# The end of attention in a three-layer transformer kernel: the last unit's h, two fc1 tiles and a layer norm moved into the last turn, the last outputs into the head pass

## Chip, cores and metric

One core of a Trainium2 chip. The metric is the device time in microseconds of one execution of the whole program; before the change the median of three timed runs is 1887.84 us.

## The reference

The input x is [8, 256, 288] (batches, tokens, channels), with a conditioning vector per batch. A first layer rotates x by matrices made from the conditioning. Then come three transformer layers, all alike but for the MLP of the third:

```python
ada = silu(c) @ W_ada + b_ada                      # six vectors per batch
h = layer_norm(x) * (1 + scale_msa) + shift_msa
q, k, v = split(h @ W_qkv + b_qkv)                 # 16 heads of 18
o = softmax(q @ k.T * 18**-0.5) @ v
x = x + gate_msa * (o @ W_proj + b_proj)
h = layer_norm(x) * (1 + scale_mlp) + shift_mlp
x = x + gate_mlp * (gelu(h @ W1 + b1) @ W2 + b2)   # 288 -> 1152 -> 288
```

In the third layer the MLP is a mixture of four experts of this size; logits xf @ W_gate choose the two best per token, a softmax over the two weighs them, and the kernel computes all four and weighs them.

## The kernel before

**Precision.** Most products are made from a rounded part and a rest: a tile has a high part (_h, _r) and a low part (_l, _lo), and a product is high x high, high x low and low x high. `seven` (L1473) is such a product over the 288 channels: seven matmuls. ScalarE (ACT) writes the high part and a plain copy, VectorE (DVE) the difference.

**Attention.** A layer l has eight turns b, one per batch of 256 tokens, each with a `first_half` and a `second_half` on each of the three compute engines. The heads are handled in eight pairs. For a pair, `scores` (L1568) makes the row maxima's scores and `maximum` (L1072) reduces them; `maxima` (L1584) and `add_maxima` (L1079) put them into q; `pair_scores` (L1594) makes the exact scores in PSUM banks 2 and 3, `exponential` (L636) turns them to p_t, and `values` (L1610) multiplies two pairs by v into bank 6. There is one score buffer in PSUM, so pair p + 1 waits for the exponential of pair p. `half_out` (L652) copies bank 6 to o_pad; `output` (L1510) transposes it, `normalise` (L1043) divides to o_tok, `output_transpose` (L1519) and `output_transposed` (L622) make o_t, `project` (L1528) multiplies by W_proj, and `update` (L1051) adds the gated result to x. These steps for turn b are done in turn b + 1: output, output_transpose and project(b, 0) in its first half, project(b, 1) in its second.

Units are batches of normalised tokens. In the second half of turn b, `next_h` (L1624) transposes the unit b + 2 into banks 0 and 1 (`transposes`, L1488), ACT's `prepare` / `modulate` (L596) scales it in three pieces of two instructions, and DVE's `rests_of_h` (L1024) makes the low part in the next first half. Units 8 and 9 of a layer are the first two of its MLP. The transposes of unit 9 stand at the end of first_half(7), its modulate pieces between the exponentials of second_half(7), and its rests behind the loop (L1140). In turns before the last, the second half also holds qk, scores and v of the next turn between its pairs; in the last turn nothing of the kind is there.

**MLP.** Chunks of 512 tokens (two units); a pass n over a chunk has nine tiles m of 128 hidden columns. `fc1(n, m)` is seven matmuls of 512 columns into bank 2 + m % 2; ACT applies Gelu twice (mid_h, mid32), DVE makes mid_l (`rest_of_mid`, L1144), and `fc2(n, m)` is twelve matmuls of 288 columns into banks 4 to 7. TensorE's order is fc1 two tiles ahead of fc2. The first pass of a layer is the head pass. In it also stand the ends of turn 7: both outputs into banks 6 and 7 before fc1(0), output_transpose behind fc2(0), both projections behind fc2(1), update behind mid_l(3). DVE runs the whole layer norm of chunk 1 (L1249) behind mid_l(0), TensorE transposes its two units behind fc2(2) and fc2(4) (PREP_HEAD). In layer 2, `logits` stands behind fc2(5), and `expert_gates_begin` copies them out of bank 1 at m = 7.

**Order.** Every engine's order is written out by hand, and semaphores tie them together; each engine runs its own list in order. ScalarE changes its function table once at each change between Exp and Gelu. SyncE issues all loads in one list; the gate of turn 7 (gate_a) and b2 are issued behind update(6, 1).

## Time and profile before

| what | value |
|---|---|
| median of the timed runs | 1887.84 us (1887.1 to 1889.0, three) |
| the profiled execution | 1889.22 us |
| its span, first to last instruction | 1887.3 us |
| TensorE (PE) busy | 1724.9 us, 91% |
| VectorE (DVE) busy | 1186.9 us, 63% |
| ScalarE (ACT) busy | 793.0 us, 42% |
| mean granted clock of TensorE | 0.956 |

Busy is the time in which an engine had an instruction in work. The granted clock (PEclk) is the share of TensorE's full 2.4 GHz; in this trace it is 1.00 or 0.50 at any moment, and a value between stands for a stretch that holds both. A matmul's duration has its pipeline's tail in it, so the time that it takes of the engine is read from one start to the next. In a timeline, equal neighbours are merged (xcount), and the bracket at the end tells how long the engine idled before and whose work ended that.

### The profile page before, as it was taken

Reading aid. Unit: us, or ns where it says so; the run is one execution under the profiler, and the core shown is the slowest. Engines: PE = TensorE matmul, PEld = TensorE weight load, DVE = VectorE, ACT = ScalarE, POOL = GpSimd, SP = SyncE. Lnnn points to the kernel's source line nnn. Section 1 sums busy time; section 2 is a strip of 40 time slices with the busy share of each in tenths; the row PEclk is TensorE's granted clock in tenths of the full one; section 3 lists DMA queues with packets and bytes.
Section 4 is the critical chain, followed back from the end, with each engine's and each line's share of the span. In section 5 each row is a group of like instructions: output and inputs, shape, how many; then the busy total and the mean of one; then the engine's idle time right before and its main releaser. Section 6 shows DMA issues by size and latency. Waiting matters only on the chain. (4 is left out here: it accounts for less than half of the span.)

```text
span 1887.3 us, 32739 instructions
## 1 busy us (share of the span) xinstructions
PE 1724.9 (91%) x13313; PEld 1418.5 (75%) x13313; DVE 1186.9 (63%) x3411; ACT 793.0 (42%) x1357; POOL 20.3 (1%) x37
## 2 busy tenths in 40 slices
PE   8778977999989998999989998999989999999998
PEld 4457855777767986777759876777668999999997
DVE  6888855677755655777746655777744644645434
ACT  2000023555544544555545444555443444544432
POOL 0300000000000000000000000000000000000000
PEclk9999996999988997999979987999979999999999
DMA  5131000000001100010010000100012211131100
GB/s 147 35 71 50 1 1 1 10 21 23 4 6 37 40 16 1 14 32 8 8 38 21 20 17 1 30 17 11 5 42 70 67 42 51 42 104 54 48 7 26
DMA packets 36119, 58.46 MB, mean 31 GB/s; under 512 B 4517, under 2 KB 30448, under 8 KB 35970
## 3 DMA queue, kind: packets, MB, share of 16 engines
q1 hardware_dynamic: 35970, 56.38, 10.7%
q8 instruction: 105, 1.72, 0.4%
q14 instruction: 44, 0.36, 0.1%
HBM read 53.78 MB, written 2.53 MB: 30 GB/s over the span
## 5 line engine op out<-in xcount | busy, mean ns | idle before, releaser
L1147 DVE TENSOR_TENSOR mid_l<-mid,mid_h 128x512 fp32r<-128x512 f32 x216 | 148.7, 692 | 267.2 <-ACT mid L724 266.0
L1075 DVE TENSOR_REDUCE nmax<-ps 128x4 f32<-128x1024 f32 x192 | 235.1, 1224 | 100.4 <-PE ps L1580 99.6
L723 ACT ACTIVATE mid_h<-ps 128x512 fp32r<-128x512 f32 x216 | 129.7, 600 | 383.8 <-PE ps L1481 383.2
L642 ACT ACTIVATE p_t<-ps 128x1024 f32<-128x1024 f32 x192 | 196.9, 1026 | 170.9 <-PE ps L1606 170.8
L1729 PE MATMUL ps<-w_h,mid_h 128*128 128x288 f32 x864 | 257.4, 298 | 9.7 <-DVE mid_l L1147 7.2
L1729 PE MATMUL ps<-w_h,mid_l 128*128 128x288 f32 x864 | 256.9, 297 | 0.0
L1729 PE MATMUL ps<-w_l,mid_h 128*128 128x288 f32 x864 | 256.6, 297 | 0.0
L1729 PEld LDWEIGHTS ps<-w_h,mid_h 128*128 128x128 f32 x864 | 164.4, 190 | 21.0 <-DVE mid_l L1147 12.0
L1729 PEld LDWEIGHTS ps<-w_l,mid_h 128*128 128x128 f32 x864 | 164.3, 190 | 8.8
L1729 PEld LDWEIGHTS ps<-w_h,mid_l 128*128 128x128 f32 x864 | 163.9, 190 | 0.0
L1606 PE MATMUL ps<-q_r,k_r 32*128 32x256 f32 x768 | 131.8, 339 | 24.9 <-ACT p_t L642 22.5
L1481 PE MATMUL ps<-h_h,w_h 128*128 128x512 f32 x432 | 141.4, 409 | 0.0
L1481 PE MATMUL ps<-h_h,w_l 128*128 128x512 f32 x432 | 136.9, 399 | 0.0
L1481 PE MATMUL ps<-h_l,w_h 128*128 128x512 f32 x432 | 136.7, 398 | 0.0
L1619 PE MATMUL ps<-p_t,v_sb 128*32 128x256 f32 x1536 | 111.9, 412 | 23.9 <-ACT p_t L642 23.8
L1606 PEld LDWEIGHTS ps<-q_r,k_r 32*128 32x128 f32 x768 | 74.3, 190 | 75.9 <-issue 31.7
L724 ACT ACTIVATE mid<-ps 128x512 f32<-128x512 f32 x216 | 128.2, 594 | 0.0
L1580 PE MATMUL ps<-k_r,q_r 32*128 32x256 f32 x768 | 99.9, 339 | 12.9 <-DVE nmax L1075 10.5
L1606 PE MATMUL ps<-q_lo,k_r 32*128 32x256 f32 x768 | 110.8, 285 | 0.0
L1606 PE MATMUL ps<-q_r,k_lo 32*128 32x256 f32 x768 | 110.4, 283 | 0.0
L574 ACT ACTIVATE sc_small<-ps,sc_small 96x1 f32<-96x1 f32 x64 | 16.5, 257 | 213.2 <-PE ps L1301 213.2
L608 ACT ACTIVATE h<-ps,mod_t 128x256 f32<-128x256 f32 x144 | 80.7, 561 | 44.8 <-PE ps L1496 44.8
(284 smaller groups left out, 3425.7 us busy)
## 6 DMA issues: line engine op xcount, KB each, us to landing
stage<-in_L_cond_w_dram SPq DMA_DIRECT2D x36, 576.0 KB
stage<-in_L_cond_w_dram SPq DMA_DIRECT2D x36, 144.0 KB
gate_a<-mods_scratch SPq DMA_DIRECT2D x24, 144.0 KB, 3.5
gate<-mods_scratch SPq DMA_DIRECT2D x24, 144.0 KB, 4.0
x_sb<-in_x_dram SPq DMA_DIRECT2D x1, 2304.0 KB, 23.7
stage<-in_L_cond_W_fc_dram SPq DMA_DIRECT2D x4, 576.0 KB
out_dram<-x_sb SPq DMA_DIRECT2D x4, 576.0 KB, 3.6
w_nat<-in_L_cond_W_dram SPq DMA_DIRECT2D x4, 567.0 KB
```

What stands on the lines that cost most here:

```text
L574: act.activation(y0, ps[0:KC, 6, j:j + 1], ACT.Sqrt, bias=tiny, scale=1.0).then_inc(s["q_sq"], 1)
L608: last = act.activation(to, src, ACT.Identity, bias=mod_t[0:rows, l, 2 * phase, k, bass.ds(at_, 1)], scale=mod_t[0:rows, l, 2 * phase + 1, ...
L642: act.activation(p_t[:, n % PSLOTS, :, :, :], ps[:, EXACT:EXACT + 2, :].rearrange("p i (m t) -> p i m t", m=LT), ACT.Exp, scale=SCALE).the ...
L723: act.activation(mid_h[:, m % RING, :], ps[:, 2 + m % 2, :], ACT.Gelu_apprx_tanh)
L724: act.activation(mid32[:, m % RING, :], ps[:, 2 + m % 2, :], ACT.Gelu_apprx_tanh).then_inc(s["m_gelu"], 1)
L1075: V.tensor_reduce(nmax[:, :, 2 * p:2 * p + 2, ONE].rearrange("p l i -> p i l"), ps[:, MAXIMA:MAXIMA + 2, :].rearrange("p i (l t) -> p i l ...
L1147: V.tensor_tensor(mid_l[:, m % RING, :], mid32[:, m % RING, :], mid_h[:, m % RING, :], ALU.subtract).then_inc(s["m_lo"], 1)
L1481: ins = pe.matmul(out, x, y, start=first and i == 0, stop=last and i == len(terms) - 1)
L1580: last = pe.matmul(ps[:, MAXIMA + i, lt * T:(lt + 1) * T], q_r[r, g, lt * P:(lt + 1) * P], k_r[r, g, :], start=True, stop=True)
L1606: last = pe.matmul(ps[:, EXACT + i, m * T:(m + 1) * T], kk[r, g, m * P:(m + 1) * P], qq[r, g, :], start=(n == 0), stop=(n == 2))
L1619: last = pe.matmul(ps[r, OUT, (g % 2) * T:(g % 2 + 1) * T], v_sb[:, b % 2, m, g * HJ + j, :], p_t[:, (t * PAIRS + 2 * g + j // 2) % PSLOTS ...
L1729: last = pe.matmul(ps[:, 4 + i, 0:C], x[:, m % RING, cols], y[slot][:, m, :], start=(m == 0 and j == 0), stop=(m == FT - 1 and j == 2))
```

## The change

- The transposes of the last unit go from the end of first_half(7) to behind scores(7, 4), its modulate pieces from between exponentials 5 to 7 to behind exponentials 1 to 3. output_transpose(6) goes behind values(7, 1) and scores(7, 7), and waits for the modulate pieces (same banks).
- The rests of that unit, and the statistics, moments and Newton steps of chunk 1's layer norm go to the start of DVE's second_half(7); the layer norm's apply comes behind the loop, before normalise of turn 7.
- fc1(0) goes between pairs 4 and 5, fc1(1) between pair 7 and values(7, 3), fc1(2) ahead of the outputs of turn 7. fc1(0) and fc1(1) of a head pass write banks 0 and 1. project(6, 1) comes ahead of pair 6, values(7, 2) behind it.
- In the head pass, output_transpose of turn 7 goes from m = 0 to m = 5, its projections to m = 6, its updates to m = 8; the transposes of chunk 1's units go from m = 2 and 4 to m = 1 and 3; logits of layer 2's head pass go from m = 5 to m = 0, their copy to m = 1.

fc1, fc2 and logits are defined earlier, with the bodies that they had (left out below, but for fc1's waits and bank).

```diff
@@ -447,6 +447,10 @@
             store(3)
             sp.wait_ge(s["l_out"], 16 * CHUNKS)
 
+        def hidden_bank(n, m):
+
+            return m if n in FIRST and m < 2 else 2 + m % 2
+
         def pass_piece(n, m):
 
             if n < FIRST[2]:
@@ -680,9 +684,14 @@
                     projected(b, 1, 1)
                     for p in (1, 2, 3):
                         exponential(b, p)
+                        if b == B - 1:
+                            prepare(b, p - 1)
+                    if b == B - 1:
+                        half_out(b, 0)
                     if b:
                         output_transposed(b - 1 + l * B)
-                    half_out(b, 0)
+                    if b < B - 1:
+                        half_out(b, 0)
 
                 def second_half(b):
 
@@ -701,7 +710,8 @@
                     for k in range(KM + 1):
                         if inside:
                             exponential(b, 5 + k)
-                        prepare(b, k)
+                        if more:
+                            prepare(b, k)
                     if more:
                         values_out(b + 1, 0)
                     if inside:
@@ -720,8 +730,9 @@
                     head = n == FIRST[l]
                     for m in range(FT):
                         act.wait_ge(s["m_f1"], n * FT + m + 1)
-                        act.activation(mid_h[:, m % RING, :], ps[:, 2 + m % 2, :], ACT.Gelu_apprx_tanh)
-                        act.activation(mid32[:, m % RING, :], ps[:, 2 + m % 2, :], ACT.Gelu_apprx_tanh).then_inc(s["m_gelu"], 1)
+                        act.activation(mid_h[:, m % RING, :], ps[:, hidden_bank(n, m), :], ACT.Gelu_apprx_tanh)
+                        act.activation(mid32[:, m % RING, :], ps[:, hidden_bank(n, m), :], ACT.Gelu_apprx_tanh
+                                       ).then_inc(s["m_gelu"], 1)
                         if head and m == TAIL_T + 2:
                             output_transposed((l + 1) * B - 1)
                         for i in range(CB):
@@ -1114,6 +1125,11 @@
                 def second_half(b):
 
                     more, norm = b + 1 < B, b + 3 < B + CB
+                    if not more:
+                        rests_of_h(units_m[l] + 1, 1, 0)
+                        ln_stats(CT, CT)
+                        ln_moments(CT)
+                        ln_newton(CT)
                     if 0 < b <= MLP_PIECES:
                         rest_of_weights(2 * l + 1, b - 1)
                     if more:
@@ -1137,7 +1153,9 @@
                 for b in range(B):
                     first_half(b)
                     second_half(b)
-                rests_of_h(units_m[l] + 1, 1, 0)
+                dve.wait_ge(s["n_T"], units_m[l] + CB)
+                for i in range(0, CT, LT):
+                    ln_apply(CT, i, LT, CT)
                 for lt in range(LT):
                     normalise((l + 1) * B - 1, lt, OUT + lt)
 
@@ -1191,16 +1209,19 @@
                         xt = x_sb[:, c * CT + i, :]
                         V.tensor_tensor(xt, xt, add[:, i, :], ALU.add).then_inc(s["m_x"], 1)
 
+                def expert_logits(c):
+
+                    g4 = slice((c % 2) * CT, (c % 2 + 1) * CT)
+                    dve.wait_ge(s["m_lg"], c + 1)
+                    link(V.tensor_copy(gm[:, 0, g4, :], ps[:, 1, 0:CT * E].rearrange("p (i e) -> p i e", i=CT)))
+                    dve.sem_inc(s["m_lgr"], 1)
+
                 def expert_gates_begin(c):
 
                     j0 = (c % 2) * CT
                     g4 = slice(j0, j0 + CT)
-                    dve.wait_ge(s["m_lg"], c + 1)
                     lgt = gm[:, 0, g4, :]
                     rank, s1, s2, tmp = gm[:, 1, g4, :], gm[:, 2, g4, :], gm[:, 3, g4, :], gm[:, 6, g4, :]
-                    start_link(V.tensor_copy(lgt, ps[:, 1, 0:CT * E].rearrange("p (i e) -> p i e", i=CT)))
-                    end_link()
-                    dve.sem_inc(s["m_lgr"], 1)
                     for j in range(E):
                         for lo, hi, op in ((0, j, ALU.is_gt), (j + 1, E, ALU.is_ge)):
                             if lo < hi:
@@ -1245,9 +1266,9 @@
                             out_of_psum(n - 1)
                         if m == 2 and not head:
                             into_x(n - 1)
-                        if head and m == 0:
-                            layer_norm(CT, CT, units_m[l] + CB)
-                        if head and m == 3:
+                        if head and l == 2 and m == 1:
+                            expert_logits(c)
+                        if head and m == TAIL_T + 3:
                             for lt in range(LT):
                                 update(B - 1, lt, lt)
                             dve.wait_ge(s["t_xd"], (l + 1) * B * LT + 1)
@@ -1274,6 +1295,8 @@
                                     dve.wait_ge(s["n_T"], units_m[l] + nxt * CB + CB)
                                 ln_apply(tile, (m - 7) * LT, LT, CT)
                         if l == 2 and e == 0 and m == 7:
+                            if not head:
+                                expert_logits(c)
                             expert_gates_begin(c)
                     if l < 2 and nxt == CHUNKS - 1:
                         dve.wait_ge(s["n_T"], units_m[l] + nxt * CB + CB)
@@ -1510,7 +1533,7 @@
                 def output(t, lt, bank=MISC):
 
                     pe.wait_ge(s["t_pve"], t * 2 + 2)
-                    if bank == MISC and lt:
+                    if bank == MISC and lt and t % B < B - 1:
                         pe.wait_ge(s["t_on"], t * LT + lt)
                     for g in range(G):
                         last = pe.transpose(ps[:, bank, g * P:(g + 1) * P], o_pad[:, g, lt * P:(lt + 1) * P], ident[:])
@@ -1625,18 +1648,66 @@
 
                     pe.wait_ge(s["t_lo"], (b + 1 + l * B) * 4 + 2 if b + 1 < B else (l + 1) * B * 4)
                     if b == B - 1:
-                        pe.wait_ge(s["t_oTe"], (l + 1) * B - 1)
+                        pe.wait_ge(s["t_oTe"], (l + 1) * B - 2)
                         pe.wait_ge(s["n_hi"], units_m[l] + 1)
                     transposes(units_a[l] + b + 2, b % 2)
 
+                def fc1(n, m):
+
+                    _, e, c, slot, buf = PASSES[n]
+                    if m == 0:
+                        pe.wait_ge(s["n_h"], units_m[l] + c * CB + CB)
+                        pe.wait_ge(s["v_done"], split_count(weight_set(l, e, c) - 1, MLP_PIECES - 1))
+                    if n == FIRST[l] and m < 2:
+                        pe.wait_ge(s["t_oTe"], (l + 1) * B - 1)
+                    elif n == FIRST[l] and m < 4:
+                        pe.wait_ge(s["t_exp"], (l + 1) * B * PAIRS)
+                    if n > FIRST[l] or m >= 3:
+                        pe.wait_ge(s["m_gelu"], n * FT + (m - 1 if m else 0))
+
...
+                    seven(ps[:, hidden_bank(n, m), :], ((lambda k: w(w1_h[slot], k)), (lambda k: w(w1_l[slot], k)), (lambda: w(w1_t[slot]))),
+                          h_cols(buf, 0, CN)).then_inc(s["m_f1"], 1)
+
+                def fc2(n, m):
...
+                def logits(c, buf):
...
                 def first_half(b):
 
-                    before = b - 1 + l * B
+                    before, last = b - 1 + l * B, b == B - 1
                     qk(b, 0, 1)
                     pair_scores(b, 0)
                     qk(b, 1, 1)
                     pair_scores(b, 1)
                     scores(b, 4)
+                    if last:
+                        pe.wait_ge(s["t_lo"], (l + 1) * B * 4)
+                        next_h(b)
                     if b:
                         output(before, 0)
                     values(b, 0)
@@ -1646,15 +1717,19 @@
                         output(before, 1)
                     pair_scores(b, 3)
                     scores(b, 6)
-                    if b:
-                        pe.wait_ge(s["t_lo"], (b + l * B) * 4 + 4)
+                    if last:
+                        values(b, 1)
+                        scores(b, 7)
+                        pe.wait_ge(s["n_hi"], units_m[l] + CB)
                         output_transpose(before)
-                    values(b, 1)
-                    scores(b, 7)
+                    else:
+                        if b:
+                            pe.wait_ge(s["t_lo"], (b + l * B) * 4 + 4)
+                            output_transpose(before)
+                        values(b, 1)
+                        scores(b, 7)
                     if b:
                         project(before, 0)
-                    if b == B - 1:
-                        next_h(b)
                     maxima(b, 1)
 
                 def second_half(b):
@@ -1666,8 +1741,18 @@
                         pair_scores(b, 4)
                     if more:
                         qk(b + 1, 1, 0)
+                    else:
+                        fc1(FIRST[l], 0)
                     if inside:
                         pair_scores(b, 5)
+                    if not more:
+                        project(b - 1 + l * B, 1)
+                        pair_scores(b, 6)
+                        values(b, 2)
+                        pair_scores(b, 7)
+                        fc1(FIRST[l], 1)
+                        values(b, 3)
+                        return
                     if b < 0 and l:
                         pe.wait_ge(s["m_gelu"], FIRST[l] * FT)
                         pe.wait_ge(s["m_fr"], FIRST[l] * CT)
@@ -1697,85 +1782,53 @@
                 for b in range(B):
                     first_half(b)
                     second_half(b)
+                fc1(FIRST[l], 2)
+                pe.wait_ge(s["t_pre"], ((l + 1) * B - 1) * LT)
                 for lt in range(LT):
                     output((l + 1) * B - 1, lt, OUT + lt)
 
...
                 for n in range(FIRST[l], FIRST[l + 1]):
                     _, e, c, slot, buf = PASSES[n]
                     nxt = prepares(n)
                     head = n == FIRST[l]
                     for m in range(FT):
-                        if m + 2 < FT:
+                        if head and m == 0:
+                            pass
+                        elif m + 2 < FT:
                             fc1(n, m + 2)
                         elif n + 1 < FIRST[l + 1]:
                             fc1(n + 1, m + 2 - FT)
                         fc2(n, m)
                         if head:
+                            if l == 2 and m == 0:
+                                pe.wait_ge(s["m_gelu"], n * FT + 2)
+                                logits(c, buf)
                             if m == TAIL_T:
+                                pe.wait_ge(s["n_hi"], units_m[l] + 2 * CB)
                                 output_transpose((l + 1) * B - 1)
                             if m == TAIL_T + 1:
                                 for lt in range(LT):
                                     project((l + 1) * B - 1, lt, lt)
                         for i in range(CB):
                             if nxt is not None and nxt < CHUNKS and m == (PREP_HEAD if head else PREP)[i]:
-                                pe.wait_ge(s["t_xd"], (l + 1) * B * LT + 1)
+                                if head:
+                                    pe.wait_ge(s["m_gelu"], n * FT + 2)
+                                else:
+                                    pe.wait_ge(s["t_xd"], (l + 1) * B * LT + 1)
                                 unit = units_m[l] + nxt * CB + i
                                 pe.wait_ge(s["n_h"], unit)
-                                if l == 2 and nxt > 1:
-                                    pe.wait_ge(s["m_lgr"], nxt - 1)
+                                if l == 2:
+                                    pe.wait_ge(s["m_lgr"], min(nxt, CB))
                                 transposes(unit, i)
                         if nxt == CHUNKS and m == PREP[0]:
                             transposes(units_a[l + 1], 0)
-                        if l == 2 and e == 0 and m == 5:
+                        if l == 2 and e == 0 and m == 5 and not head:
                             if nxt is not None:
                                 pe.wait_ge(s["n_h"], units_m[l] + nxt * CB + CB)
                             logits(c, buf)
 
-TAIL_T = 0
-PREP, PREP_HEAD = (0, 3), (2, 4)
+TAIL_T = 5
+PREP, PREP_HEAD = (0, 3), (1, 3)
 
 
 # ---- launch: one core; inputs and outputs as the reference has them ----
```

## Rows read from the trace of the kernel before

**Rows 1.** The page, part 1: busy us, share of the span, instructions of each engine.
```profile
PE 1724.9 (91%) x13313; PEld 1418.5 (75%) x13313; DVE 1186.9 (63%) x3411; ACT 793.0 (42%) x1357; POOL 20.3 (1%) x37
```

**Rows 2.** Two stretches, layer 0: length, busy us per engine, PEclk, DMA share, GB/s.
```profile
552.00:554.00 2.00, 0.97 (x12) 0.77 (x12) 0.57 (x1) 0.35 (x1) 0.00 (x0) 1.00 0.00 0
...
558.00:560.00 2.00, 2.00 (x20) 1.32 (x12) 0.00 (x0) 0.00 (x0) 0.00 (x0) 0.50 0.00 0
```

**Rows 3.** Timeline, PE, layer 0: start us, us, engine line op, xcount [idle before].
```profile
542.41 1.07 PE L1619 MATMUL ps<-p_t,v_sb 128*32 128x256 f32 x16 [0.25 <-ACT p_t L642]
...
547.60 1.07 PE L1619 MATMUL ps<-p_t,v_sb 128*32 128x256 f32 x16 [0.26 <-ACT p_t L642]
...
549.03 1.72 PE L1535 MATMUL ps<-wp,o_t 96*128 96x288 f32 x6
...
552.63 0.39 PE L1606 MATMUL ps<-q_r,k_r 32*128 32x256 f32 x2 [0.78 <-DVE q_r L1083]
...
554.72 0.38 PE L1606 MATMUL ps<-q_r,k_r 32*128 32x256 f32 x2 [1.12 <-ACT p_t L642]
```

**Rows 4.** The same timeline further on: pair 6, project(6,1), fc1(0), fc1(1).
```profile
558.68 0.58 PE L1606 MATMUL ps<-q_r,k_r 32*128 32x256 f32 x2
...
560.26 3.25 PE L1535 MATMUL ps<-wp,o_t 96*128 96x288 f32 x6
...
571.65 1.20 PE L1481 MATMUL ps<-h_h,w_h 128*128 128x512 f32 x2
...
574.78 1.05 PE L1481 MATMUL ps<-h_h,w_h 128*128 128x512 f32 x2
```

**Rows 5.** The same: fc1(2), fc2(0), output_transpose, fc2(1), fc1(4).
```profile
577.05 0.63 PE L1481 MATMUL ps<-h_h,w_h 128*128 128x512 f32 x2
...
578.67 0.30 PE L1729 MATMUL ps<-w_h,mid_h 128*128 128x288 f32 x1
...
580.27 0.82 PE L1524 MATMUL ps<-ident,o_tok 128*96 128x128 f32 x6
...
584.92 0.40 PE L1729 MATMUL ps<-w_h,mid_h 128*128 128x288 f32 x1 [2.21 <-DVE mid_l L1147]
...
590.98 0.84 PE L1481 MATMUL ps<-h_h,w_h 128*128 128x512 f32 x2
```

**Rows 6.** Timeline of DVE, layer 0: last low part, update, add_maxima, layer norm, mid_l.
```profile
541.73 0.69 DVE L1069 TENSOR_TENSOR k_lo<-ps,k_r 128x512 fp32r<-128x512 f32 x1
...
550.85 0.46 DVE L1058 TENSOR_TENSOR upd<-ps,gate_a 128x288 f32<-128x288 f32 x1 [0.48 <-PE ps L1535]
...
551.88 0.69 DVE L1083 TENSOR_TENSOR q_r<-ps,q_r 128x512 fp32r<-128x512 f32 x1
...
576.81 1.53 DVE L988 BATCH_NORM_STATS2 st<-x_sb 128x6 f32<-128x288 f32 x4
...
584.18 1.89 DVE L1147 TENSOR_TENSOR mid_l<-mid,mid_h 128x512 fp32r<-128x512 f32 x3
```

**Rows 7.** Timeline of ACT: table load and exponential; half_out(7,1) and table load.
```profile
314.26 1.28 ACT L642 ACT_TABLE_LOAD   x1
...
315.55 1.03 ACT L642 ACTIVATE p_t<-ps 128x1024 f32<-128x1024 f32 x1
...
568.21 0.60 ACT L657 ACTIVATE o_pad<-ps 128x512 f32<-128x512 f32 x1 [1.15 <-PE ps L1619]
...
568.82 1.28 ACT L723 ACT_TABLE_LOAD   x1
```

**Rows 8.** Timeline of PE, layers 1 and 2: pair 4 and fc1(4).
```profile
958.67 0.39 PE L1606 MATMUL ps<-q_r,k_r 32*128 32x256 f32 x2 [0.79 <-DVE q_r L1083]
...
995.35 0.83 PE L1481 MATMUL ps<-h_h,w_h 128*128 128x512 f32 x2
...
1366.84 0.39 PE L1606 MATMUL ps<-q_r,k_r 32*128 32x256 f32 x2 [0.78 <-DVE q_r L1083]
...
1404.62 0.84 PE L1481 MATMUL ps<-h_h,w_h 128*128 128x512 f32 x2
```

More of the change, by code:

```diff
@@ new lines, in fc2 @@
+                def fc2(n, m):
+                    _, e, c, slot, buf = PASSES[n]
+                    pe.wait_ge(s["m_lo"], n * FT + m + 1)
+                    if m == 0 and n == FIRST[l]:
+                        pe.wait_ge(s["t_on"], (l + 1) * B * LT)
+                    for i in range(CT):
+                        if m == 0 and n > FIRST[l]:
+                            pe.wait_ge(s["m_fr"], (n - 1) * CT + i + 1)
+                        cols = slice(i * P, (i + 1) * P)
+                        for j, (x, y) in enumerate(((mid_h, w2_h), (mid_h, w2_l), (mid_l, w2_h))):
+                            last = pe.matmul(ps[:, 4 + i, 0:C], x[:, m % RING, cols], y[slot][:, m, :],
+                                             start=(m == 0 and j == 0), stop=(m == FT - 1 and j == 2))
+                        if m == FT - 1:
+                            last.then_inc(s["m_f2"], 1)
@@ new lines, in logits @@
+                def logits(c, buf):
+                    pe.wait_ge(s["w_g"], 6)
+                    for i in range(CT):
+                        last = seven(ps[:, 1, i * E:(i + 1) * E],
+                                     ((lambda k: h_h[buf][:, k, i * P:(i + 1) * P]), (lambda k: h_l[buf][:, k, i * P:(i + 1) * P]),
+                                      (lambda: h_tl[buf][0:TROWS, i * P:(i + 1) * P])),
+                                     ((lambda k: wg_h[:, k, :]), (lambda k: wg_l[:, k, :]), (lambda: wg_t[0:TROWS, :])))
+                    last.then_inc(s["m_lg"], 1)
@@ L1718, in fc2 @@
-                def fc2(n, m):
-                    _, e, c, slot, buf = PASSES[n]
-                    pe.wait_ge(s["m_lo"], n * FT + m + 1)
-                    if m == 0 and n == FIRST[l]:
-                        pe.wait_ge(s["t_on"], (l + 1) * B * LT)
-                    for i in range(CT):
-                        if m == 0 and n > FIRST[l]:
-                            pe.wait_ge(s["m_fr"], (n - 1) * CT + i + 1)
-                        cols = slice(i * P, (i + 1) * P)
-                        for j, (x, y) in enumerate(((mid_h, w2_h), (mid_h, w2_l), (mid_l, w2_h))):
-                            last = pe.matmul(ps[:, 4 + i, 0:C], x[:, m % RING, cols], y[slot][:, m, :],
-                                             start=(m == 0 and j == 0), stop=(m == FT - 1 and j == 2))
-                        if m == FT - 1:
-                            last.then_inc(s["m_f2"], 1)
@@ L1744, in _ @@
-                fc1(FIRST[l], 0)
-                fc1(FIRST[l], 1)
                 for n in range(FIRST[l], FIRST[l + 1]):
```

21 lines of the change are left out of this document (2 added, 19 removed).

## The prediction

> **What bounds the kernel now.** I read the page first: TensorE is busy for 91% of the span [rows 1], so the time is TensorE's work, the speed at which it runs and the few places where it waits. Then the waits and the stretches around the end of attention in each of the three layers. Rows 2 are two such stretches of layer 0: at 552 us TensorE is busy for half the time at the high level of its clock (granted 1.00, 2.4 GHz), and at 558 us it is fully busy at granted 0.50, the low level. The timeline of the last turn says why. Pair 4 starts at 552.63 and pair 5 at 554.72, after 1.12 us of idling for the exponential [rows 3], and the matmuls behind pair 5 wait as long again: the last turn has nothing of a next turn to put between its pairs. Behind this thin stretch the clock falls. From then on work takes double: four score groups of a pair 1.58 us (558.68 to 560.26), a projection 3.25 against 1.72 before, an fc1 tile 3.13 (571.65 to 574.78) against 1.62 (577.05 to 578.67) [rows 3 to 5]. The clock is back by 577. In the head pass fc2(1) then waits 2.21 us for mid_l, because VectorE runs the next chunk's layer norm from 576.81 to 584.18 ahead of it [rows 5, 6]. Layers 1 and 2 repeat it. I measure from the start of pair 4 to the start of fc1(4), by when the same work is done: 38.35 us (552.63 to 590.98), 36.68 (958.67 to 995.35) and 37.78 (1366.84 to 1404.62) [rows 3, 5, 8].
>
> **First half of the last turn: this gets later.** The last unit's transposes now stand ahead of output(6,0), and they wait for all of q_lo and k_lo; the last of these starts at 541.73 and takes 0.69 [rows 6], so it ends at 542.42. Six transposes cost 0.82 with their tail [rows 5], the four of the output some 0.5, so values(7,0) starts near 543.7 where it starts at 542.41 now [rows 3]: 1.3 later. The three modulate pieces (two ACT instructions each, an estimate of 1 us, as long as one exponential of 1.03 [rows 7]) now stand between exponentials 1, 2, 3 of this half. TensorE needs about 1 us per pair while an exponential runs, so a piece fits beside it; I add nothing. values(7,1) then starts at 548.9 (547.60 now [rows 3]) and ends at 550.0. Behind it come scores 7 (0.4), output_transpose (0.82), three copies to o_t on ACT (0.9), project(6,0) 1.72, update (550.85 to 551.88, 1.03) and add_maxima 0.69 [rows 3, 5, 6]. Today output_transpose is ahead of values(7,1), so that the copies are hidden by it; this cover is gone. The sum is 555.7 for pair 4 with the semaphore times: **3.1 us later per layer**. Bounds: 1.3 if the copies were still hidden, 5 if modulate pieces delay two exponentials by 1 us each.
>
> **Second half: this gets shorter.** At the high clock it is four pairs at 0.85 (half of 1.58, and the 2.09 spacing less the 1.12 wait is 0.97 with its tail), fc1(0), fc1(1), fc1(2) at 1.62, project(6,1) at 1.55, values at 1.0 twice: 3.4 + 4.9 + 1.6 + 2.0 = 11.9 us [rows 3 to 5]. fc1(0) needs the h of unit 1, whose rests VectorE computes right behind add_maxima (1.1 us): TensorE waits 0.2 after pair 4. fc1(0) hides exponential 4, the projection exponential 5, values(7,2) nearly exponential 6 (0.2 left), fc1(1) exponential 7. fc1(2) ends at 555.7 + 12.3 = 568.0. The layer norm's 7.4 us (576.81 to 584.18 [rows 6]) move into VectorE's idle second half: statistics and Newton from 556.7 to 561.7, update(6,1), apply until 565.2; normalise is not asked for before 568.5. If this cover went, each us past 568.5 would be a us of fc2(0). SyncE's b2 load stands behind update(6,1), as today, and its user now comes some 8 us behind that update; gate_a is used much later, at m = 8.
>
> **Head pass.** What is late next is fc2(0). half_out starts at 566.4, 0.60; the table load 1.28 [rows 7]; gelu 0 in two instructions 1.1, to 569.45. VectorE normalises both outputs (0.75 each, behind transposes that end at 568.6 and 569.1), until 570.1, then mid_l(0) 0.69: fc2(0) starts at 570.85, after some 1.9 us of idle TensorE. Today an fc1 tile lies over the table load. Then fc2(0) 1.60 (578.67 to 580.27), fc1(3) 1.62, fc2(1) 1.60 [rows 5]: 575.7. Still owed against today's state are output_transpose (0.6) and two projections (3.1): **579.4 instead of 590.98**, 26.7 us from the old pair 4. The gain at the high clock is 38.35, 36.68 and 37.78 less 26.7 each: 11.6 + 10.0 + 11.1 = 32.7 us. The logits of layer 2 move from m = 5 to m = 0; as many instructions, nothing counted.
>
> **The table load.** The trace shows the load starting 0.01 us behind half_out (568.21 + 0.60, then 568.82), and another one whose first activation starts 0.01 us behind its end (314.26 + 1.28, 315.55) [rows 7]. So nothing but 1.28 stands above. The Trainium skill (ScalarE: Activation LUTs, What ACT_TABLE_LOAD costs) gives a drain of about 1.38 us on top of 1.28 for each switch. By it gelu 0 would come 1.4 us later, which VectorE's normalise hides for 0.65; it would add an estimated 0.7 us per layer and 2 us in all. The rows speak against it.
>
> **What the clock takes back.** The clock fell after TensorE was about half idle for 4 us, with small score matmuls between [rows 2, 3]. In the new order the thinnest places are 550 to 555.7 (idle about 1.0 and 1.6 us, beside a projection) and the 1.9 us before fc2(0). For the second I charge each layer 1.6 us (an fc1 tile's worth at the low clock, 3.13 - 1.62 = 1.5 [rows 4, 5]): 4.8. For the first I take even odds in each layer, and that dense fc1(0) brings the clock back: a pair and an fc1 tile at the low level cost 0.7 + 1.5 = 2.2 more; half of three is 3.3. Forecast: 32.7 - 4.8 - 3.3 = 24.6 us. The profiled execution took 1889.22 us (span 1887.3 and 1.9 around it), so a like one would take 1864.6; the median of the timed runs is 1.4 lower, 1887.84, which gives **1863 us**.
>
> **Rivals.** (a) The clock holds everywhere: 1887.84 - 32.7 = 1855. For it: TensorE has hardly a gap in the new second half. Against: the 1.9 us gap. (b) The clock falls near pair 4 and stays low until fc1(2), since pair scores use few rows of the array and today's low stretch outlasted projection and pairs [rows 4]. Price per layer: 4 x 0.73 + 3 x 1.5 + 1.6 + 1.9 = 10.9 of the gain. In all layers nothing is left (32.7 - 4.8 - 32.7: 1893, at best 1888 with hidden waits taken off); in one or two of them 1869 to 1878. (c) Slower: the clock falls in the first half already, since its three waits (unit, copies, add_maxima) come close together. Then projection and maxima too run low, 2.1 us more per layer on top of (b): 1887.84 + 4.8 + 6.3 = 1899. It decides if the granted clock is 0.5 from before project(6,0) until fc1(2) in all layers; for against it, the waits of the first half are under 1.6 us each and no 4 us there are half idle. (d) The moved modulate pieces hold up the exponentials: 2 us more in each first half, 1869. (e) The change does not do what it says, as fc1(0) waits for h and only moves the idle time: nearly the same as today. Against: on VectorE only update(6,1) stands in that half, so h is ready 1.1 us behind add_maxima.
>
> (f) ScalarE pauses around the table switch for longer than the load shows, which today's wait for an fc1 tile hides, since gelu 0 stands behind that wait. The rows on either side of a load show 0.01 us [rows 7]; were it a whole exponential (1 us), some 0.4 us per layer would be left behind the normalising, 1 us in all: 1864, inside the forecast.
>
> **Chances.** Forecast within 6 us 0.50; (a) 0.13; (b) in one or two layers or (d) 0.25; (b) in all or (e) 0.06; (c) 0.04; (f) 0.02. A measurement here tells 0.2% (3.8 us) from nothing. Faster takes the first three cases and the last, and part of the fourth: 0.92; same 0.03; slower 0.05. Range 1851 to 1878: it leaves out (c), (b) in all and a little of (a).
>
> **What would show it.** Pair 4 later by about 3 us against the turn's start; no 1.12 us waits between pairs 4 to 7; fc1(0), fc1(1) there at 1.62 each and granted clock 1.00; the 2.21 us wait of fc2(1) gone and one of about 1.9 before fc2(0). The forecast is wrong if the granted clock is 0.5 through the second half, or if ScalarE's exponentials start late in the first.

## The result, and the profile after

The changed kernel takes 1873.92 us in the median of seven runs (1870.68 to 1886.57), the kernel before 1888.43 on the same chip: a ratio of 0.9936, 95% interval 0.9911 to 0.9961. The gain is 14.5 us between the medians and 12.1 between the means, whose ratio is 0.9936. The changed kernel's runs lie 16 us apart where those of the kernel before lie within 2.3. The profiled execution took 1873.92 us, its span is 1872.2. From its page, busy time with share and instructions:

```profile
PE 1717.6 (92%) x13313; PEld 1413.3 (75%) x13313; DVE 1187.2 (63%) x3411; ACT 793.0 (42%) x1357; POOL 20.3 (1%) x37
```

TensorE has the same 13313 matmuls as in [rows 1] and is busy 7.3 us less. The answer lies in the last turn. TensorE's timeline of layer 0 in the changed kernel, first half of turn 7, from the transposes to pair 4:

```profile
544.04 0.41 PE L1518 MATMUL ps<-ident,xn 128*128 128x128 f32 x2 [0.95 <-DVE k_lo L1080]
...
550.43 1.94 PE L1642 MATMUL ps<-p_t,v_sb 128*32 128x256 f32 x16 [1.11 <-ACT p_t L646]
552.29 0.79 PE L1603 MATMUL ps<-k_r,q_r 32*128 32x256 f32 x4
553.02 1.24 PE L1547 MATMUL ps<-ident,o_tok 128*96 128x128 f32 x6
555.27 1.73 PE L1558 MATMUL ps<-wp,o_t 96*128 96x288 f32 x6 [1.01 <-ACT o_t L630]
...
558.70 0.39 PE L1629 MATMUL ps<-q_r,k_r 32*128 32x256 f32 x2 [1.26 <-DVE q_r L1094]
```

Three of the waits were forecast: 0.95 us for k_lo at the transposes, 1.01 for the copies to o_t, 1.26 for add_maxima. The fourth, 1.11 for the exponential ahead of values(7,1), was not named: output_transpose, 0.82 us, no longer stands before it. They are new, or longer than the 0.26 and 0.78 of [rows 3]. But values(7,1) at 550.43 takes 1.94 us and not the 1.07 that it took in [rows 3]: the clock has fallen here already, at the end of this fourth wait. It is back for the projection at 555.27, 1.73 us as before.

The same timeline from fc1(0) to fc2(0), first rows of the groups (values(7,2) and the last pieces of groups left out):

```profile
559.72 0.73 PE L1504 MATMUL ps<-h_h,w_h 128*128 128x512 f32 x2
560.29 0.73 PE L1504 MATMUL ps<-h_h,w_l 128*128 128x512 f32 x2
560.82 1.05 PE L1504 MATMUL ps<-h_l,w_h 128*128 128x512 f32 x2
...
562.23 0.58 PE L1629 MATMUL ps<-q_r,k_r 32*128 32x256 f32 x2
...
563.80 3.25 PE L1558 MATMUL ps<-wp,o_t 96*128 96x288 f32 x6
566.98 0.58 PE L1629 MATMUL ps<-q_r,k_r 32*128 32x256 f32 x2
...
570.42 0.58 PE L1629 MATMUL ps<-q_r,k_r 32*128 32x256 f32 x2
...
572.00 1.22 PE L1504 MATMUL ps<-h_h,w_h 128*128 128x512 f32 x2
...
574.88 1.07 PE L1642 MATMUL ps<-p_t,v_sb 128*32 128x256 f32 x16
575.88 0.73 PE L1504 MATMUL ps<-h_h,w_h 128*128 128x512 f32 x2
...
577.61 1.04 PE L1539 MATMUL ps<-ident,o_pad 128*128 128x128 f32 x8
580.30 0.40 PE L1685 MATMUL ps<-w_h,mid_h 128*128 128x288 f32 x1 [1.66 <-DVE mid_l L1165]
```

None of the 1.12 us waits of [rows 3] is left; one row runs into the next up to the outputs at 577.61, and fc2(0) waits 1.66. Yet fc1(0), which starts with 0.73 for two matmuls, has 1.05 for two at 560.82; the projection takes 3.25 as in [rows 4], and only values(7,3) at 574.88, 1.07, is fast again. Busy time and granted clock in stretches of 2 us (as in [rows 2]):

```profile
549.00:551.00 2.00, 0.89 (x18) 0.45 (x14) 1.43 (x2) 1.85 (x4) 0.00 (x0) 0.86 0.00 0
551.00:553.00 2.00, 2.00 (x20) 0.75 (x12) 0.00 (x0) 0.85 (x2) 0.00 (x0) 0.50 0.03 8
557.00:559.00 2.00, 0.74 (x8) 0.50 (x8) 1.88 (x4) 0.00 (x0) 0.00 (x0) 1.00 0.00 0
561.00:563.00 2.00, 2.00 (x10) 1.25 (x10) 1.69 (x10) 0.00 (x0) 0.00 (x0) 0.50 0.00 0
571.00:573.00 2.00, 2.00 (x12) 1.60 (x11) 0.00 (x0) 0.89 (x1) 0.00 (x0) 0.50 0.78 234
575.00:577.00 2.00, 2.00 (x21) 1.24 (x19) 0.00 (x0) 0.97 (x2) 0.00 (x0) 1.00 0.38 130
```

At 557 TensorE is busy for 0.74 of 2 us; at 561 to 573 it is fully busy at 0.50. The whole stretch from pair 4 to fc2(0) in layers 0, 1 and 2:

```profile
558.70:580.30 21.60, 19.89 (x115) 13.40 (x115) 10.59 (x39) 8.35 (x11) 0.00 (x0) 0.68 0.26 83
962.09:979.26 17.17, 15.33 (x115) 10.64 (x115) 10.61 (x39) 8.36 (x11) 0.00 (x0) 0.90 0.33 103
1360.88:1384.01 23.13, 21.42 (x115) 13.98 (x115) 10.60 (x39) 8.56 (x12) 0.00 (x0) 0.63 0.29 64
```

The same instructions take 21.60, 17.17 and 23.13 us, at a mean clock of 0.68, 0.90 and 0.63. In layer 1 the clock was low for some 3.4 us (0.10 of 17.17, twice, since low is half), in the others for 14 and 17. In layer 1 it fell too, and came back with no more than the same fc1(0) behind pair 4 (first row of fc1(0), first row of pair 5's second half, project(6,1)):

```profile
963.12 0.97 PE L1504 MATMUL ps<-h_h,w_h 128*128 128x512 f32 x2
...
966.92 0.28 PE L1629 MATMUL ps<-q_r,k_r 32*128 32x256 f32 x2
...
967.37 1.72 PE L1558 MATMUL ps<-wp,o_t 96*128 96x288 f32 x6
```

Its fc1(0) ran almost wholly at the low clock (0.97 for the first two matmuls, against 0.73 in layer 0).

A table for the parts, all read as distances between starts in the timelines (us; layers 0, 1, 2; fc2(9) is the second pass's fc2(0)):

| kernel | pair 0 to pair 4 | pair 4 to fc2(0) | fc2(0) to fc2(9) |
|---|---|---|---|
| before | 15.07, 15.08, 15.08 | 26.04, 26.10, 24.96 | 37.95, 36.19, 45.84 |
| changed | 19.62, 18.08, 19.57 | 21.60, 17.17, 23.13 | 33.91, 33.85, 38.52 |
| fill_first | 18.14, 20.72, 18.14 | 15.58, 15.57, 15.60 | 33.83, 33.90, 37.00 |
| early_fill | 16.26, 16.26, 16.27 | 15.58, 15.58, 15.57 | 33.84, 33.83, 37.03 |

In all, the nine parts of a row sum to 242.3 us before and to 225.4 after, 16.9 less. The rest of the span is 1.8 us longer, 1.5 of it ahead of the first last turn (pair 0 at 539.08 against 537.56), in stretches that the change does not touch. The same stretch ends between 534.8 and 539.1 in the profiled executions of the kernels below, so single executions differ there by some us.

### The profile page after: what moved, and what is told of

Its sections match the earlier page's. It is cut to its first block, busy times and chain, and to the rows that moved or that the text cites. A ratio compares the mean times of both kernels' runs of the same rounds, so it can differ in the third digit from the quotient of the medians.

```text
span 1872.2 us, 32745 instructions
## 1 busy us (share of the span) xinstructions
PE 1717.6 (92%) x13313; PEld 1413.3 (75%) x13313; DVE 1187.2 (63%) x3411; ACT 793.0 (42%) x1357; POOL 20.3 (1%) x37
## 4 chain that ended last, share of the span: by engine, by line
PE 77%; DVE 14%; ACT 6%; issue 2%; DMA 1%; POOL 0%; DVEq 0%; SPq 0%; ACTq 0%; POOLq 0%
PE ps L1504 29%; PE ps L1685 18%; PE ps L1629 7%; PE ps L1642 5%; PE ps L1558 4%; ACT p_t L646 4%; DVE nmax L1086 3%; PE ps L1324 2%; PE ps L1603 2%; PE ps L1333 2%; PE ps L1613 1%; PE ps L1518 1%; PE ps L1318 1%; DVE k_lo L1080 1%; PE ps L1368 1%
## 5 line engine op out<-in xcount | busy, mean ns | idle before, releaser
L1685 PEld LDWEIGHTS ps<-w_h,mid_h 128*128 128x128 f32 x864 | 163.7, 189 | 18.2 <-DVE mid_l L1165 9.0
```

The source lines that it names most:

```text
L1685: last = pe.matmul(ps[:, 4 + i, 0:C], x[:, m % RING, cols], y[slot][:, m, :], start=(m == 0 and j == 0), stop=(m == FT - 1 and j == 2))
```

## The experiments

All were timed in five rounds beside the kernel before, which took 1889.25, 1887.93 and 1888.82 us in the three sets. The added matmuls of some kernels are 512 columns wide, write a PSUM bank that nothing reads until it is written anew, and their results are not used:

```diff
+                def fill(bank, count):
+
+                    for _ in range(count):
+                        pe.matmul(ps[:, bank, :], h_h[1][:, 0, 0:P], h_h[1][:, :, 0:T], start=True, stop=True)
```

### fill_first: added matmuls in two waits of the first half

```diff
+                    if b == B - 1:
+                        fill(MISC, 4)
                     if b:
                         project(before, 0)
                     maxima(b, 1)
+                    if b == B - 1:
+                        fill(MAXIMA + 1, 6)
```

> The changed kernel with added matmuls whose results are not used (512 columns each, into a free PSUM bank) in two waits of the last turn's first half: four ahead of project(6,0), six behind the maxima's transposes. Theory 1 (the missing gain is the clock, which falls because these waits are thin): the granted clock stays 1.00 through the last turn, or falls later and comes back sooner; pair 4 to fc2(0) shrinks in layers 0 and 2 from 21.6 and 23.1 us to about 17, and the time is 1862 to 1868 us with less spread than the changed kernel's 1871 to 1887. Theory 2 (the low stretch comes from the pairs' own thin scores in the second half, whatever the first half does): pair 4 to fc2(0) stays above 21 us in at least two layers, the time is 1873 us or more. The added matmuls themselves cost at most 0.3 us a layer at the high clock.

Measured: 1857.32 us (1856.66 to 1859.42), ratio 0.9833 (0.9817 to 0.9850). Thirty added matmuls made the program 17 us faster than the changed kernel (medians), and its five runs lie within 2.8 us. The windows of pair 4 to fc2(0) in layers 0 to 2, and of pair 0 to pair 4 in layer 1:

```profile
555.70:571.28 15.58, 13.80 (x117) 9.64 (x116) 10.56 (x39) 8.37 (x11) 0.00 (x0) 1.00 0.36 114
952.79:968.36 15.57, 13.80 (x116) 9.63 (x115) 10.53 (x39) 8.36 (x11) 0.00 (x0) 1.00 0.36 115
1351.14:1366.74 15.60, 13.82 (x117) 9.64 (x116) 10.56 (x39) 8.37 (x11) 0.00 (x0) 1.00 0.39 96
932.07:952.79 20.72, 18.15 (x152) 13.45 (x152) 12.22 (x30) 9.66 (x16) 0.00 (x0) 0.84 0.00 1
```

The granted clock is 1.00 from pair 4 to fc2(0) in each layer and the stretch takes 15.6 us. Theory 1 holds and theory 2 falls: the pairs and fc1 tiles of the second half keep a high clock once they have it. In layer 1 it still fell, ahead of the first added matmuls (mean 0.84 of 20.72 us), and was back by pair 4. The gain was larger than I expected (1862 to 1868), since fallen layers cost more than I had taken.

### fill_both: seven more ahead of fc2(0)

```diff
+                        if head and m == 0:
+                            fill(3, 7)
                         fc2(n, m)
```

> As fill_first, and seven more such matmuls in the wait ahead of fc2(0) of each head pass (bank 3). Theory 1: low stretches in the head pass go as well, another 1 to 3 us less in all than fill_first. Theory 2 (the head pass's low stretches cost little, as layers 0 and 1 of the changed kernel had none there): the same as fill_first within 1 us.

Measured: 1856.76 us (1856.45 to 1859.29), 0.9829 (0.9812 to 0.9845): the same as fill_first. The wait of 1.66 us ahead of fc2(0) costs itself and no clock: in fill_first's profiled run the head passes are at 1.00 in all three layers without these seven. That this is so because fc1(2) before it and fc2(0) behind it are dense is my reading and was not tested. Theory 2 holds here.

### fill_maxima and fill_project: one of the two waits each

> The changed kernel with only the six added matmuls behind the maxima's transposes, none ahead of project(6,0). If the wait for add_maxima ahead of pair 4 is what lets the clock fall for the second half, this alone keeps pair 4 to fc2(0) near 15.6 us and the time is 1857 to 1862 us. If the wait for the copies has as great a part, one layer in three still falls: 1862 to 1870.

> The changed kernel with only the four added matmuls ahead of project(6,0). The wait of 1.3 us for add_maxima stays. If that wait decides, the clock still falls at pair 4 in about two layers and the time stays at 1868 to 1875 us. If both waits have an equal part: 1860 to 1867.

Measured: fill_maxima (the `fill(MAXIMA + 1, 6)` alone) 1857.06 us (1854.85 to 1858.57), 0.9835 (0.9822 to 0.9848). fill_project (the `fill(MISC, 4)` alone) 1870.41 us (1864.92 to 1871.31), 0.9900 (0.9887 to 0.9914). The wait for add_maxima ahead of pair 4 decides: with it filled, pair 4 to fc2(0) is 15.61, 15.53 and 15.57 us though the first half still fell in all layers (19.62, 22.25 and 19.63 to pair 4). fill_project's time is as expected; its profiled run, the fastest of its runs, shows only part of the reason: layer 1 fell at pair 4 (17.17), layers 0 and 2 earlier, in the first half (20.76 and 20.73), and were high again for the second (15.64).

### before_fill: the kernel before, nothing moved

```diff
                     maxima(b, 1)
+                    if b == B - 1:
+                        fill(MAXIMA + 1, 3)
...
                     if inside:
+                        if not more:
+                            fill(MAXIMA + 1, 4)
                         pair_scores(b, 5)
```

and four each ahead of values(7, 2) and values(7, 3) likewise.

> The kernel before, with added matmuls of 512 columns whose results are not used in the waits of the last turn's second half: three behind the maxima, four ahead of each of pair 5, values(7,2) and values(7,3). Nothing is moved. Theory 1 (most of what the change gained, and could gain, is TensorE's clock in the last turn): the 20.5, 20.5 and 17.1 us at the low clock between pair 4 and fc2(0) go, this part shrinks from 26 to about 19 us, and the kernel takes 1868 to 1875 us with no reordering. Theory 2 (the gain is the waits that the fc1 tiles cover): within 4 us of 1888.

Measured: 1869.84 us (1868.33 to 1870.68), 0.9894 (0.9878 to 0.9910). Pair 4 to fc2(0) of layer 0:

```profile
550.11:568.71 18.60, 16.94 (x128) 11.87 (x129) 5.36 (x13) 10.88 (x16) 0.00 (x0) 1.00 0.29 96
```

18.60 us at 1.00 where [rows 3, 5] have 26.04. So in the kernel before, 7.4, 7.6 and 6.4 us of this stretch were clock (26.04, 26.10 and 24.96 against 18.60, 18.53 and 18.54), and the 3 us between 18.5 and 15.6 are what the reordering saves in waits. Some 2.4 us of the 21.4 are lost again in the head passes (38.52, 38.18 and 45.72), where nothing was added. Theory 1 holds; with no reordering at all it is as fast as the changed kernel, or faster (0.9894 against 0.9936 and, in a second set, 0.9919).

### early_copy: the modulate pieces earlier, output_transpose ahead of values(7,1)

```diff
-                            prepare(b, p - 1)
-                    if b == B - 1:
-                        half_out(b, 0)
+                            for k in ((0, 1), (2,), ())[p - 1]:
+                                prepare(b, k)
...
                     if last:
-                        values(b, 1)
-                        scores(b, 7)
                         pe.wait_ge(s["n_hi"], units_m[l] + CB)
                         output_transpose(before)
+                        values(b, 1)
+                        scores(b, 7)
```

> The changed kernel, with two modulate pieces behind exponential 1 of the last turn and the third behind exponential 2, and output_transpose(6) and its copies ahead of values(7,1) again, as before the change. If the wait of project(6,0) for the copies (about 1 us) and the place of output_transpose are what makes pair 4 late, pair 0 to pair 4 is 16 to 16.5 us at the high clock instead of 18.1 (15.1 before the change): 5 us less in three layers. Theory 1 adds that the half is then denser, so that the clock falls less often: 1862 to 1868 us in all. If the exponentials are held up by the two pieces, pair 0 to pair 4 stays at 18.

Measured: 1865.58 us (1856.63 to 1866.84), 0.9865 (0.9843 to 0.9886). Pair 0 to pair 4 is 16.19, 16.19 and 16.21 us. TensorE in layer 1, project(6,0), maxima and pair 4:

```profile
952.76 1.72 PE L1556 MATMUL ps<-wp,o_t 96*128 96x288 f32 x6
954.32 0.60 PE L1611 MATMUL ps<-ident,nmax 128*128 128x128 f32 x4
956.18 0.38 PE L1627 MATMUL ps<-q_r,k_r 32*128 32x256 f32 x2 [1.26 <-DVE q_r L1092]
```

The projection has no wait before it any more; the 1.26 us ahead of pair 4 is left. And pair 4 to fc2(0), layers 0 to 2:

```profile
554.70:577.83 23.13, 21.41 (x116) 13.98 (x116) 10.61 (x39) 8.51 (x12) 0.00 (x0) 0.63 0.24 77
956.18:971.82 15.64, 13.81 (x115) 9.62 (x115) 10.62 (x39) 8.36 (x11) 0.00 (x0) 1.00 0.38 113
1350.16:1373.31 23.15, 21.44 (x116) 13.92 (x116) 10.61 (x39) 8.39 (x12) 0.00 (x0) 0.63 0.26 64
```

Layer 1 has the clock and 15.64 us, layers 0 and 2 lose it for 17 us and take 23.1. This is one of the four slower runs (1866.63); the fifth took 1856.63. The wait term was right; that a denser first half is enough to keep the clock was not.

### early_fill: both together

early_copy with `fill(MAXIMA + 1, 6)` behind the maxima.

> early_copy and, as in fill_first, six added 512-column matmuls behind the maxima's transposes of the last turn (results not used); none ahead of project(6,0), which no longer waits. The two effects are of different kinds, waits and clock, and should add up: pair 0 to pair 4 16.2 us, pair 4 to fc2(0) 15.6 us, no low clock in the last turn in any layer, so 2 us a layer less than fill_first's 18.1: 1850 to 1853 us. If the low clock of early_copy's layers 0 and 2 comes from elsewhere than the wait for add_maxima, pair 4 to fc2(0) stays at 23 in one or two layers and the time at 1860 or more.

Measured: **1845.36 us** (1843.43 to 1847.76), 0.9775 (0.9762 to 0.9787), 42.6 us less than the kernel before and the fastest of all. Pair 4 to fc2(0):

```profile
552.72:568.30 15.58, 13.80 (x117) 9.63 (x116) 10.56 (x39) 8.36 (x11) 0.00 (x0) 1.00 0.37 114
945.52:961.10 15.58, 13.80 (x117) 9.63 (x116) 10.56 (x39) 8.36 (x11) 0.00 (x0) 1.00 0.38 114
1337.96:1353.53 15.57, 13.79 (x117) 9.62 (x116) 10.55 (x39) 8.36 (x11) 0.00 (x0) 1.00 0.41 96
```

Each layer's last turn is now 16.26 and 15.58 us at a clock of 1.00. It is 5 us faster than the range expected. The expectation went out from fill_first, which still lost 2.6 us to the clock in layer 1's first half (20.72 against 18.14). The profiled execution, the fastest of the four, also has shorter stretches from each head pass to the next last turn: 327.12 and 326.76 us, against 329.8 and 328.2 in the changed kernel's. The profiled executions of the other kernels have 323 to 331 there; why was not tested.

### ln_head: the layer norm back in the head pass

```diff
                     if not more:
                         rests_of_h(units_m[l] + 1, 1, 0)
-                        ln_stats(CT, CT)
-                        ln_moments(CT)
-                        ln_newton(CT)
...
+                        if head and m == 0:
+                            dve.wait_ge(s["n_T"], units_m[l] + CB)
+                            layer_norm(CT, CT, units_m[l] + CB)
```

and the four `ln_apply` behind the loop go.

> The changed kernel with one part undone: chunk 1's layer norm (statistics to apply) stands behind mid_l(0) of the head pass again, all else as changed. The layer norm takes 7.4 us there, and fc1(1) and fc1(2) are done already, so fc2(1) has only fc2(0) and fc1(3), 3.2 us, to hide it: it waits about 4.7 us a layer, and the clock falls behind that. 14 us more than the changed kernel in sum, 2 to 5 more with the clock: 1886 to 1893 us. If the move of the layer norm is worth nothing, the time is as the changed kernel's, 1871 to 1879.

Measured: 1890.64 us (1879.15 to 1898.96), 1.0012 (0.9990 to 1.0034). TensorE at fc2(0) and fc2(1), layer 1:

```profile
974.86 0.40 PE L1682 MATMUL ps<-w_h,mid_h 128*128 128x288 f32 x1 [1.66 <-DVE mid_l L1159]
...
982.82 0.40 PE L1682 MATMUL ps<-w_h,mid_h 128*128 128x288 f32 x1 [4.51 <-DVE mid_l L1159]
```

fc2(1) waits 4.51 us for mid_l, and the clock falls behind that wait. The move of the layer norm is worth 6.2 and 6.3 us in layers 0 and 1 (fc2(0) to fc2(9) 40.1 against 33.9) and 2.3 in layer 2: 15 us by the parts, 16 to 17 by the medians. Both carry the noise of the clock: these runs lie 20 us apart, and the profiled one is their fastest, 1879.15. Without the move the rest of the change gains nothing that can be told from noise.

### fc1_pair: both fc1 tiles behind pair 4

```diff
                         fc1(FIRST[l], 0)
+                        fc1(FIRST[l], 1)
...
                         pair_scores(b, 7)
-                        fc1(FIRST[l], 1)
                         values(b, 3)
```

> The changed kernel with fc1(0) and fc1(1) both between pair 4 and pair 5, so that TensorE has 14 dense matmuls in one go there and none between pair 7 and values(7,3); no added work. Theory (a fallen clock stays low since single fc1 tiles, thin pair scores and the projection alternate; a dense block brings it back): in the layers where it falls ahead of pair 4, pair 4 to fc2(0) is 18 to 21 us and not 21.6 to 23.1, at the high clock 16.5 (1 us more, for exponential 7 that nothing hides now). In all 1865 to 1872 us. If a dense block does not matter, fallen layers stay at 23 or more and the time is 1875 to 1880.

Measured: 1868.04 us (1865.78 to 1871.36), 0.9891 (0.9877 to 0.9906). Layer 0 from fc1(0) on, first rows of fc1(0), fc1(1), pair 5, values(7,3), fc2(0):

```profile
559.27 0.73 PE L1504 MATMUL ps<-h_h,w_h 128*128 128x512 f32 x2
...
561.62 1.05 PE L1504 MATMUL ps<-h_h,w_h 128*128 128x512 f32 x2
...
564.27 0.39 PE L1629 MATMUL ps<-q_r,k_r 32*128 32x256 f32 x2
...
571.02 1.07 PE L1642 MATMUL ps<-p_t,v_sb 128*32 128x256 f32 x16 [1.11 <-ACT p_t L646]
...
576.45 0.40 PE L1685 MATMUL ps<-w_h,mid_h 128*128 128x288 f32 x1 [1.66 <-DVE mid_l L1165]
```

and the windows from pair 4 to fc2(0):

```profile
558.24:576.45 18.21, 15.26 (x116) 10.85 (x116) 10.60 (x39) 8.36 (x11) 0.00 (x0) 0.91 0.35 97
958.19:976.42 18.23, 15.27 (x115) 10.83 (x116) 10.61 (x39) 8.38 (x11) 0.00 (x0) 0.91 0.31 97
1356.86:1375.11 18.25, 15.30 (x115) 10.83 (x115) 10.61 (x39) 8.38 (x11) 0.00 (x0) 0.91 0.32 81
```

The clock fell in all three layers and came back within the dense block: at 561.62 two matmuls take 1.05, by pair 5 at 564.27 a first row takes 0.39 again. Every layer takes 18.2 us at a mean of 0.91, some 3.4 us at the low clock; values(7,3) pays 1.11 for its exponential. So a fallen clock is paid for mostly by how long it stays down, and the order has a part in that. What the stretch takes if it never falls was not seen.

The order is not the whole of it. In the kernels with single tiles (changed, its repetition, early_copy, fill_project, ln_head) the profiled runs have eleven falls behind pair 4, beside one where the clock was low already. Four, all in layer 1, ended after 3.4 us too, with fc1(0) alone; there the clock (read in stretches of 0.2 us) had fallen 0.3 to 0.6 us into fc1(0), so that most of the tile came behind the fall. In the seven that lasted 14 or 17 us it had fallen 0.7 to 1.1 us into fc1(0). fc1_pair's falls came 0.4, 1.0 and 1.1 us in, and all three ended after 3.4. So how much dense work follows the fall fits all fourteen, and a second tile in the same place was enough in all three. These are places read from the traces; no run moved them on purpose.

### after_again: the changed kernel once more

> The changed kernel itself once more, on the chip of fc1_pair, for the spread. If the clock falls or not by where the waits happen to lie in time, its runs scatter again over several us (1868 to 1887), each layer's last turn in one of a few lengths (pair 0 to pair 4: 18.1, 19.6 or 20.7; pair 4 to fc2(0): 15.6, 17.2, 21.6 or 23.1), and the median is 1871 to 1878.

Measured: 1874.77 us (1869.85 to 1877.16), 0.9919 (0.9906 to 0.9932). The profiled run has pair 0 to pair 4 at 19.58, 18.08 and 21.39 us and pair 4 to fc2(0) at 23.13, 17.16 and 22.99: the same lengths again in most places, 21.39 a new one. In that layer, 2, the clock fell at values(7,1) and stayed at 0.50 through project(6,0) and pair 4 to about 1376 us, within fc1(1). Rival (c) had this for all three layers; it came in one. The six runs lie 7.3 us apart and not 16.

## Where the prediction was right and where it was wrong

The direction was right and 1873.9 lies in its range, but the gain is 14.5 us by the medians and 12.1 by the means, where 24.9 was forecast (1887.84 to 1863). The prediction's own sign of being wrong, a granted clock of 0.5 through the second half, came for most of it in layers 0 and 2 (14 of 21.6 and 17 of 23.1 us). By its steps:

- **Which clock and which waits bound the last turn:** right. The 1.12 us waits are gone, and before_fill shows the clock's share of [rows 2 to 4]: 7.4, 7.6 and 6.4 us in layers 0, 1 and 2.
- **First half 3.1 us later:** 3.0 where the clock holds (18.08 in layer 1 against 15.08). The hidden modulate pieces, the lost cover of the copies (1.01) and the wait for k_lo (0.95) are as worked out. The 1.11 us ahead of values(7,1) is in the sum, but was not seen as a wait, and the clock fell there in layers 0 and 2.
- **Second half and head up to fc2(0), 15.15 us at the high clock:** 15.6 measured in fill_first. The idle time ahead of fc2(0) is 1.66 (forecast 1.9).
- **Layer norm hidden:** right; it ends at 570.5, normalise comes at 578.2, and its move is worth 15 us of the gain.
- **Gain at the high clock, 32.7:** 3.8 too small. With fill_first's parts (67.55 for layers 0 and 1, taken from layer 0, and 70.74 for layer 2, all at 1.00) the sum is 205.8 against 242.3: 36.5 us. Layers 0 and 1 gain 11.5 and 9.8, as forecast (11.6 and 10.0); layer 2 gains 15.1 where 11.1 was forecast. The prediction counted nothing for moving layer 2's logits. In the kernel before they wait for h_tl, and behind them the clock is at 0.50 from about 1423 to 1429.5 us (first rows of logits, and two matmuls of the fc1 tile behind them):

```profile
1420.06 0.38 PE L1481 MATMUL ps<-wg_h,h_h 128*128 128x4 f32 x2 [0.86 <-DVE h_tl L1030]
...
1424.68 1.05 PE L1481 MATMUL ps<-h_h,w_l 128*128 128x512 f32 x2
```

  In fill_first this head pass has no wait behind fc2(0) and no low stretch. Wait and low stretch cost 0.86 and half of about 6.8 us, 4.3 in all.
- **What the clock takes back: this step failed.** For the last turn the prediction charged 3.3 us in all, from even odds and from 2.2 us for a fall that fc1(0) ends. Measured, it is 18.1: pair 0 to pair 4 has 1.5, 0 and 1.5 us over 18.1, pair 4 to fc2(0) has 6.0, 1.6 and 7.5 over 15.6. The clock fell in all three layers, and fc1(0) alone brought it back only in layer 1. For the waits ahead of fc2(0) 4.8 were charged. The same wait, 1.66 us in each layer, cost no clock in layers 0 and 1; 1.6 us went in layer 2 (38.52 against 37.0), where the clock fell at 1390 us, 6 us behind that wait and just behind the moved logits. So by the table's sums 19.6 (36.5 less the 16.9 that were left) in place of 8.1, 11.5 more; less the 3.8 by which the high-clock gain was larger, and with the 1.8 of the stretches elsewhere, that is 9.5 of the missing 10.4 us. The text had the mechanism (rival b, 10.9 a layer, 1869 to 1878 for one or two layers) and gave it, with rival (d), a quarter of the chance; it is the case that came, in two layers, at 6 to 7.5 us and not 10.9. That the total still lies in the stated range is in part luck: layer 2's logits gave back 4 us that nothing was counted for. What misled me was to judge the new first half by its single waits, each under 1.6 us, and to treat an fc1 tile as dense enough wherever the fall comes; with two in a row all three falls ended early.
- **The table load:** the changed kernel is where its end is on the path. ACT, half_out, load and first Gelu of layer 0:

```profile
576.02 0.60 ACT L661 ACTIVATE o_pad<-ps 128x512 f32<-128x512 f32 x1 [2.88 <-PE ps L1642]
576.63 1.28 ACT L733 ACT_TABLE_LOAD   x1
577.93 0.60 ACT L733 ACTIVATE mid_h<-ps 128x512 fp32r<-128x512 f32 x1
```

The Gelu starts 0.02 us behind the load's end (576.63 + 1.28), and the load 0.01 behind half_out. No drain is to be seen beside the 1.28 us; the Trainium skill (ScalarE: Activation LUTs, What ACT_TABLE_LOAD costs) has 1.38 us for it, and here the measurement decides.

What stays open: what in the first half makes the clock fall in one layer and execution and not in the next. The fills show which wait decides for the second half, and fc1_pair what brings the clock back, not the rule.

## What to carry to other kernels

When an edit adds small waits near light matmuls, price the clock apart from the waits, by how long the work behind them would stay at the low level: here 19.6 of 36.5 us went that way, and six added matmuls per layer in one wait of 1.3 us were worth 17 us. Look at the scatter of the runs too: 16 us between runs of one kernel, where the kernel before had 2 to 8, went with a clock that stays down for a different time in each. A small scatter proves nothing, since the same kernel's second set had 7. Once the clock falls, put the dense work right behind the fall and in one piece: two tiles together ended three falls of three early, single tiles between light work four of eleven.

## What the runs showed of the hardware that was not expected

A fully busy TensorE does not mean that the clock returns. In the changed kernel, layer 0, it is busy for every 2 us between 561 and 573 at a granted 0.50, with pair scores of 32 rows, values of 32 columns, a projection and single fc1 tiles; with two fc1 tiles in a row it was back after 3.4 us. The Trainium skill (TensorE: Matmul & The Clock Gate, What's actually happening) says that the clock is set by how busy the engine has been recently; that fits the falls, which come behind waits. For the return the busy time that a trace shows is not the measure here: 12 us of it did not suffice. Unused matmuls placed in waits cost nothing measurable in time: fill_both with 51 of them and fill_maxima with 18 end at 1856.8 and 1857.1 us.
